# Feed-forward weight rounding in portions inside the expert stage, routed weights spread unit by unit

### What does this kernel compute?

```python
# L0 ffn: sigmoid router, top 2 of 8 experts, and a shared expert
scores = sigmoid(xt @ gate_w.T); top_scores, sel = top_k(scores, 2)
routed_x = xt[token_idx] * slot_scores          # the weight scales the input
out_r += silu(routed_x @ w1[e].T) * (routed_x @ w3[e].T) @ w2[e].T * mask
out = silu(xt @ sw1.T) * (xt @ sw3.T) @ sw2.T + out_r
# L1 attention: 32 heads of 8, rotary positions, softmax, out projection + bout
# L1 ffn: both matmuls with operands rounded to float8 (e4m3)
scale_w = max(max(abs(w)) / 448, 1e-6);  w8 = (w / scale_w).astype(float8_e4m3fn)
h = square(relu(fp8_matmul(x, w_fc)));   out = fp8_matmul(h, w_proj)
```

### Which lines change?

In the expert stage the raw feed-forward weights are loaded behind the expert weights, and VectorE takes their maxima and rounds them in portions, one behind each unit's product. The routed weights are split into three bfloat16 parts and transposed once; a selecting matmul and a ScalarE copy then spread one expert's weights for one unit. The shared expert, which needs no routed weight, comes first in each half; the up projections of units 0 and 1 stand ahead of the transposes. The sums of four token tiles stand in two PSUM banks, which are zeroed by matmuls. In the attention the maxima, scales and roundings are gone, and the bias adds stand in steps 2 to 5. In the feed-forward layer ScalarE forms two scaled squares for each block (the second one larger by 2^20), and VectorE rounds in three passes where there were four. The hidden query and key buffers of the layer behind it stand in `XT`.

```diff
-    r = router_room(g, room, E)
+    sc, sig, rank, c, res = (room.take(NT * 8) for _ in range(5))
+    eq, gt = room.take(NT, 8, 8), room.take(NT, 8, 8)
+    parts, sel = room.take(NT, 96, dt=BF16), room.take(8, P, dt=BF16)
+    cT, zeros = room.take(TOK, dt=BF16, rows=96), room.take(HALF, dt=BF16)
+    cb = room.take(2, HALF)
...
+    last.at = 14336
+    raw8 = last.take(4, TOK)
+    g.f1_w8 = w8 = raw8.rearrange("p a b -> p (a b)")[:, 0:2 * TOK].bitcast(BF16)
...
+        sp.dma_start(raw8[:, 0:2], d["f1_fc"].rearrange("p k n -> p (k n)")).then_inc(s["f1_weights"], 16)
+        sp.dma_start(raw8[:, 2:4], d["f1_proj"].rearrange("p f n -> p (f n)")).then_inc(s["f1_weights"], 16)
+
+    def gpsimd(pool):
+        pool.memset(zeros, 0.0).then_inc(s["f0_made"], 1)
+        pool.memset(parts, 0.0).then_inc(s["f0_made"], 1)
+        for m in range(3):
+            pool.wait_ge(s["f0_made"], m + 2)
+            pool.tensor_copy(sel[32 * m:32 * m + 32], g.ident[32 * m:32 * m + 32, 32 * m:32 * m + 8]
+                             .unsqueeze(2).to_broadcast([32, 8, P])).then_inc(s["f0_made"], 1)
+        pool.wait_ge(s["f1_wmax"], 1)
+        pool.partition_all_reduce(f1.allmax[:, 1:3], f1.amax[:, 1:3], P, bass.bass_isa.ReduceOp.max).then_inc(s["f1_allmax"], 1)
+
+    def unit_of(k):
+        half, e = k // E, (k - 1) % E
+        return half, E - 1 if k % E == 0 else k % E - 1
+
+    def routed(k):
+        half, e = unit_of(k)
+        return 8 * half + e
...
     def tensor(pe):
-        def down(half, e):
-            pe.wait_ge(s["f0_h"], half * E + e + 1)
+        pe.wait_ge(s["f0_weights"], 64)
+        pe.wait_ge(s["xt_ready"], xt_done)
+        for t in range(NT):
+            for kt in range(KD):
+                ins = pe.matmul(g.ps[:, 3 * HALF + t * 8:3 * HALF + (t + 1) * 8], g.XT[:, kt, t * P:(t + 1) * P],
+                                w_gate[:, kt, :], start=(kt == 0), stop=(kt == KD - 1))
+        ins.then_inc(s["f0_logits"], 1)
+        up(pe, 0)
+        up(pe, 1)
+        pe.wait_ge(s["f0_made"], 5)
+        pe.wait_ge(s["f0_parts"], 1)
+        for t in range(NT):
+            ins = pe.transpose(g.bank(2, rows=96).bitcast(BF16)[:, t * P:(t + 1) * P], parts[:, t, :], g.identb)
+        ins.then_inc(s["f0_cT_psum"], 1)
+
+        def spread(k):
+            n = routed(k)
+            half, e = unit_of(k)
+            if n == 0:
+                pe.wait_ge(s["f0_cT"], 1)
+            if n >= 2:
+                pe.wait_ge(s["f0_cb"], n - 1)
+            pe.matmul(g.bank(2 + n % 2), sel[0:96, e, :], cT[:, half * HALF:(half + 1) * HALF], start=True, stop=True)\
+              .then_inc(s["f0_cb_psum"], 1)
+
+        def down(k):
+            half, e = unit_of(k)
+            pe.wait_ge(s["f0_h"], k + 1)
             for t in range(4):
-                ins = pe.matmul(g.bank(t, D), hT[:, (half * E + e) % 2, t * P:(t + 1) * P], w_down[:, e, :],
-                                start=(e == 0), stop=(e == E - 1))
+                ins = pe.matmul(g.ps[:, t * D:(t + 1) * D], hT[:, k % 2, t * P:(t + 1) * P], w_down[:, e, :],
+                                start=False, stop=False, skip_group_check=True)
             ins.then_inc(s["f0_down"], 1)
 
-        pe.wait_ge(s["f0_cb"], 16)
-        for half in range(2):
-            for e in range(E):
-                if e + 1 < E:
-                    up(pe, half, e + 1)
-                elif half == 0:
-                    up(pe, 1, 0)
-                if e == 0:
-                    pe.wait_ge(s["f0_sum_free"], half + 1)
-                down(half, e)
+        for k in range(2 * E):
+            if 0 < k < 2 * E - 1:
+                if (k + 1) % E:
+                    spread(k + 1)
+                up(pe, k + 1)
+            if k % E == 0:
+                pe.wait_ge(s["f0_sum_free"], k // E + 1)
+                for bank in range(2):
+                    pe.matmul(g.bank(bank), g.identb, zeros, start=True, stop=True)
+            down(k)
+            if k == 0:
+                spread(1)
...
     def scalar(act):
-        for half in range(2):
-            for e in range(E):
-                q = (half * E + e) % 2
-                act.wait_ge(s["f0_gc"], half * E + e + 1)
-                act.activation(th[:, q], gc[:, q], ACT.Tanh, scale=0.5).then_inc(s["f0_th"], 1)
+        act.wait_ge(s["f0_logits"], 1)
+        act.activation(sig, g.ps[:, 3 * HALF:3 * HALF + NT * 8], ACT.Exp, scale=-1.0).then_inc(s["f0_exp"], 1)
+        for k in range(2 * E):
+            if k == 1:
+                act.wait_ge(s["f0_cT_psum"], 1)
+                act.copy(cT, g.bank(2, rows=96).bitcast(BF16)).then_inc(s["f0_cT"], 1)
+            if k % E:
+                n = routed(k)
+                act.wait_ge(s["f0_cb_psum"], n + 1)
+                act.wait_ge(s["f0_read"], k)
+                act.copy(cb[:, n % 2], g.bank(2 + n % 2)).then_inc(s["f0_cb"], 1)
+            act.wait_ge(s["f0_gc"], k + 1)
+            act.activation(th[:, k % 2], gc[:, k % 2], ACT.Tanh, scale=0.5).then_inc(s["f0_th"], 1)
 
     def vector(dve):
         step = g.dve_steps
-        step(dve.memset(r.cb[:, E - 1, :], 1.0))
-        dve.wait_ge(s["f0_cb"], 16)
+
+        def round_weights(k):
+            t, phase = divmod(k - 6, 3)
+            t1, t2 = tmp[:, 0], tmp[:, 1]
+            if k < 4:
+                if k == 0:
+                    dve.wait_ge(s["f1_weights"], 32)
+                step(dve.tensor_reduce(parts_max[:, k:k + 1], raw8[:, k, :], AX.X, ALU.max, apply_absolute_value=True))
+                if k == 3:
+                    dve.tensor_reduce(f1.amax[:, 1:3], parts_max.rearrange("p (a b) -> p a b", b=2), AX.X, ALU.max).then_inc(s["f1_wmax"], 1)
+            elif k == 5:
+                dve.wait_ge(s["f1_allmax"], 1)
+                step(dve.tensor_scalar(f1.scale[:, 1:3], f1.allmax[:, 1:3], 1 / FP8_MAX, 1e-6, ALU.mult, ALU.max))
+                step(dve.reciprocal(f1.inv[:, 1:3], f1.scale[:, 1:3]))
+            elif k >= 6 and phase == 0:
+                step(dve.tensor_scalar(t1, raw8[:, t, :], f1.inv[:, 1 + t // 2:2 + t // 2], None, ALU.mult))
+                step(dve.tensor_scalar(t2.bitcast(U32), t1.bitcast(U32), 0x7F800000, None, ALU.bitwise_and))
+            elif k >= 6 and phase == 1:
+                step(dve.tensor_scalar(t2, t2, LOW, 1.5 * 2 ** 20, ALU.max, ALU.mult))
+                step(dve.tensor_tensor(t1, t1, t2, ALU.add))
+            elif k >= 6:
+                step(dve.tensor_tensor(w8[:, t * TOK:(t + 1) * TOK], t1, t2, ALU.subtract))
...
+        step(dve.scalar_tensor_tensor(c, rank, 1.5, sc, ALU.is_lt, ALU.mult))
+        dve.wait_ge(s["f0_made"], 5)
+        part = lambda m: parts[:, :, 32 * m:32 * m + 8]
+        step(dve.tensor_copy(part(0), t3(c)))
+        step(dve.tensor_tensor(t3(res), t3(c), part(0), ALU.subtract))
+        step(dve.tensor_copy(part(1), t3(res)))
+        dve.tensor_tensor(part(2), t3(res), part(1), ALU.subtract).then_inc(s["f0_parts"], 1)
...
+                if k % E == 0:
+                    dve.tensor_copy(gc[:, q], g.bank(4 + 2 * q)).then_inc(s["f0_gc"], 1)
+                    dve.tensor_scalar(uc[:, q], g.bank(5 + 2 * q), 0.5, None, ALU.mult).then_inc(s["f0_read"], 1)
+                else:
+                    n = routed(k)
+                    dve.wait_ge(s["f0_cb"], n + 1)
+                    dve.tensor_tensor(gc[:, q], g.bank(4 + 2 * q), cb[:, n % 2], ALU.mult).then_inc(s["f0_gc"], 1)
+                    dve.scalar_tensor_tensor(uc[:, q], g.bank(5 + 2 * q), 0.5, cb[:, n % 2], ALU.mult, ALU.mult).then_inc(s["f0_read"], 1)
                 dve.wait_ge(s["f0_th"], k + 1)
                 step(dve.scalar_tensor_tensor(tt[:, q], th[:, q], 1.0, gc[:, q], ALU.add, ALU.mult))
                 dve.wait_ge(s["f0_down"], k + 1)
                 ins = dve.tensor_tensor(hT[:, q], tt[:, q], uc[:, q], ALU.mult)
                 ins.then_inc(s["f0_h"], 1)
+                round_weights(k)
...
-        dve.wait_ge(s["f1_weights"], 32)
-        for k in range(2):
-            ins = dve.tensor_reduce(f1.amax[:, 1 + k:2 + k], raw8[:, k * KD * 4 * D:(k + 1) * KD * 4 * D], AX.X, ALU.max,
-                                    apply_absolute_value=True)
-        ins.then_inc(s["f1_wmax"], 1)
-
-        def weight_scales():
-            dve.wait_ge(s["f1_allmax"], 1)
-            step(dve.tensor_scalar(f1.scale[:, 1:3], f1.allmax[:, 1:3], 1 / FP8_MAX, 1e-6, ALU.mult, ALU.max))
-            step(dve.reciprocal(f1.inv[:, 1:3], f1.scale[:, 1:3]))
-            step(dve.tensor_copy(f1.inv_w.rearrange("p (a b) -> p a b", b=2), f1.inv[:, 1:3].unsqueeze(2).to_broadcast([P, 2, 2])))
-
-        def round_weights(t):
-            part = slice(t * TOK, (t + 1) * TOK)
-            step(quantise(dve, step, w8[:, part], raw8[:, part], f1.inv_w[:, t:t + 1], tmp[:, 0:TOK], tmp[:, TOK:]))
...
-            if n == 1:
-                weight_scales()
+            if 2 <= n < 2 + B:
+                k = n - 2
```

(96 more changed lines are left out.)

5 lines of the change are left out of this document (removed).

### What does the profiler show before the change?

How to read it: one execution, slowest core, us unless ns; L and a number is a source line. 1 busy time by engine, 2 the same in 40 slices (tenths; PEclk the granted TensorE clock), 3 DMA queues, 4 the chain that set the end, 5 groups by cost and what they waited for, 6 DMA issues and landing times.

```text
span 1841.1 us, 24122 instructions
## 1 busy us (share of the span) xinstructions
PE 1443.3 (78%) x7605; PEld 1023.8 (56%) x7611; DVE 1047.8 (57%) x2145; ACT 706.1 (38%) x1793; POOL 245.6 (13%) x343
## 2 busy tenths in 40 slices
PE   6888699768974558978987299737888888779998
PEld 3444465534432335665756299726777777555554
DVE  6899645786675957474565222244555555634444
ACT  4555121257753624343343022125555555321110
POOL 2122100110000002112020300043222222000000
PEclk9899799868987679999989599958999999979999
DMA  3322200200000010000010578531111110100100
GB/s 130 114 91 83 109 1 1 66 2 4 4 4 3 0 63 1 29 1 29 0 65 0 213 275 308 176 99 66 57 57 57 63 62 28 43 0 28 40 33 23
DMA packets 38180, 111.94 MB, mean 61 GB/s; under 512 B 4840, under 2 KB 18992, under 8 KB 32864
## 3 DMA queue, kind: packets, MB, share of 16 engines
q1 hardware_dynamic: 36576, 106.84, 16.5%
q0 software_dynamic: 1536, 4.20, 0.7%
HBM read 84.87 MB, written 26.15 MB: 60 GB/s over the span
## 4 chain that ended last, share of the span: by engine, by line
PE 55%; DVE 21%; issue 8%; ACT 7%; POOL 5%; DMA 1%; DVEq 1%; POOLq 0%; ACTq 0%; SPq 0%
PE psum L1813 5%; PE psum L2384 5%; DVE roomA L556 4%; PE psum L2393 3%; PE psum L721 3%; PE psum L1513 3%; PE psum L1567 3%; PE psum L2130 3%; ACT roomA L2152 2%; PE psum L1822 2%; PE psum L2065 2%; PE psum L936 2%; PE psum L2103 2%; PE psum L2362 2%; POOL roomA L108 2%
## 5 line engine op out<-in xcount | busy, mean ns | idle before, releaser
L2168 ACT ACTIVATE roomA<-psum,roomA 128x256 f32<-128x256 f32 x128 | 59.9, 477 | 117.7 <-DVE roomA L2228 117.7
L1168 DVE TENSOR_REDUCE roomB<-psum 128x2 f32<-128x512 f32 x128 | 83.8, 688 | 36.2 <-PE psum L936 35.2
L2384 PE MATMUL psum<-roomA,roomB 128*128 128x512 f32 (+1 forms) x192 | 86.3, 599 | 0.0
L1919 DVE SCALAR_TENSOR_TENSOR roomA<-roomA,psum 128x512 f32<-128x512 f32 x23 | 15.9, 690 | 119.9 <-ACT roomA L1856 119.9
L2433 ACT ACTIVATE roomA<-psum 48x512 f32<-48x512 f32 (+1 forms) x32 | 19.0, 595 | 163.3 <-PE psum L2384 163.3
L1590 ACT ACTIVATE roomA<-psum,roomA 128x128 f32<-128x128 f32 (+1 forms) x128 | 52.7, 417 | 72.9 <-DVE roomA L1631 72.9
L1487 POOL TENSOR_TENSOR roomA<-roomA 128x1024 f32<-128x1024 f32 x20 | 47.0, 2349 | 240.8 <-DVE roomA L1624 240.8
L2091 PE MATMUL psum<-own,roomA 128*128 128x128 f32 x256 | 41.7, 288 | 42.9 <-ACT roomA L2176 42.9
L2103 PE MATMUL psum<-roomA 128*128 128x256 f32 x256 | 70.3, 399 | 4.5 <-DVE roomA L2240 4.4
L1513 PE MATMUL psum<-own,roomB 128*128 128x512 f32 x160 | 72.7, 606 | 1.2 <-DVE own L254 1.1
L556 DVE TENSOR_TENSOR_SCAN roomA<-roomA 128x1024 f32<-128x1024 f32 x32 | 73.1, 2284 | 0.0
(11 more groups left out here) (413 smaller groups left out, 3597.6 us busy)
## 6 DMA issues: line engine op xcount, KB each, us to landing
roomB<-m_w_dram SPq DMA_DIRECT2D x12, 1536.0 KB, 7.9
roomA<-m_w_dram SPq DMA_DIRECT2D x11, 1536.0 KB
a_kv_ready<-roomB SPq DMA_DIRECT2D x32, 512.0 KB, 3.1
roomA<-a_kv_ready SPq DMA_DIRECT2D x8, 1024.0 KB, 4.8
roomA<-a_kv_ready SPq DMA_DIRECT2D x16, 512.0 KB, 3.7
roomB<-f_w_dram SPq DMA_DIRECT2D x8, 752.0 KB, 4.3
roomB<-a_w_dram SPq DMA_DIRECT2D x4, 1280.0 KB, 5.9
m_rows<-roomA SPq DMA_DIRECT2D x1, 2944.0 KB, 10.1
```

Of the source, the lines that this page charges most:

```text
L1168: dve.tensor_reduce(maxneg[:, hp // 8, :, m, hp % 8], g.bank(m).rearrange("p (q k) -> p q k", k=S), AX.X, ALU.max, negate=True).then_inc(s ...
L2384: ins = pe.matmul(g.bank(bank, rows=m), gu[:, kt, at:at + m], xg[:, q, kt, half * HALF:(half + 1) * HALF], start=(kt == 0), stop=(kt == KD ...
```

### What were the times without the change?

| what | before |
|---|---|
| median of 3 runs | 1841.94 us (1841.6 to 1846.01) |
| the profiled execution: its own time, its span | 1842.98 us, 1841.1 us |
| busy in the span: TensorE, VectorE, ScalarE, GpSimd | 78%, 57%, 38%, 13% |
| mean granted TensorE clock | 0.894 |

### What did the forecast say?

TensorE was taken to bound the expert stage, with VectorE work on the attention's chain and pacing the feed-forward blocks. Savings of 9.6 + 4.1 + 9 + 5.5 = 28 us gave 1814 us, range 1805 to 1826.

### What happened to the run time?

The kernel now needs 1.6% less time.

The changed kernel takes 1814.84 us (median of 4 runs, 1813.24 to 1816.05) against 1842.59 us before on the same chip (1841.6 to 1846.01): 27.75 us less, a ratio of 0.9843 (95% interval 0.9826 to 0.986). The forecast was 1814. The profiled execution took 1816.05 us, its span is 1814.3 us, its mean granted TensorE clock 0.898 (0.894 before).

A forecast was written before the change was run, and what follows sets the result against it.

The forecast's parts named there:

- The expert stage's term, 9.6 us: Expert stage: dropping the 14.6 us spreading block and 0.6 us eviction, less 5.6 us of new work, saves about 9.6 us.
- TensorE set the pace: Expert stage: TensorE's 3.43 us up-projection plus 1.73 us down-projection per unit bound it; VectorE's four passes hide behind.
- units are moved and not removed: Expert stage: unit 1's up-projection and unit 0's down-projection run while routing finishes, but their work remains.
- The portions are hidden: Expert stage: rounding portions of 1.2 to 1.9 us make VectorE about 4.8 us against TensorE's 5.4, so stay hidden.
- The feared case: Expert stage: portions put up-projection, VectorE and down-projection in series; 18 units lose 50 us, about 1864 us; slower 0.02.
- The attention's first term, 4.1 us: Attention's start: 4.48 us of maxima and about 0.6 us of scales go; moved bias adds give some 1 us back.
- The attention's last steps, 9 us: Attention's end: without 11.5 us of VectorE roundings and bias adds, TensorE's scores, weighting and output projections close up, 9 us.
- The feed-forward layer's term, 5.5 us: Feed-forward stage: eight blocks each lose one 0.694 us pass, fused passes still cost 1.225 us, ScalarE stays hidden; 5.5 us.

### Why the total was right and two of its terms were not

**The main cause.** The kernel went from 1842.59 to 1814.84 us, most of all because the block of 128 small matmuls that spread the routed weights ahead of the first unit is off TensorE's path. From unit 0's up projection to the last sum the expert stage takes 103.9 us in place of 114.6. With the old spreading put back into the changed kernel it took 114.8 us and the kernel 1830.93 us; with the new one alone in the kernel before it took 103.1 us. Brought to the same mean granted clock (0.894, by 1.07 us per 0.001), called equal clock from here on, that is 11.4 us of time one way and 8.9 us the other.

**The expert stage's term, 9.6 us, was somewhat small.** The forecast took away 15.2 us (the block and an eviction of 0.6 us) and gave back 5.6 us. TensorE set the pace, as the forecast said. The stretch got 10.8 us shorter, so 4.4 us came back: the eight transposes took 0.45 us where about 1.0 was assumed, the zeroing at the half's boundary fell into a wait, and a spreading matmul took 0.22 us. That units are moved and not removed held: the up projections take 3.44 us each as before. Part of the 10.8 us hangs on the clock. Four kernels with the new spreading whose logits ran at a granted clock of 0.50, as in the kernel before, have 103.1 to 103.3 us for the stretch, 11.3 to 11.5 us less than before. Ahead of the units, the norm got 0.8 us longer by GpSimd's new casts (last section), which no term had.

**The portions are hidden, as forecast.** With the roundings put back into the attention, VectorE had 17.4 us less work in the expert stage, and the units took 103.12 us; with the portions in, at the same clock of the first up projections, 103.25 and 103.29 us. So the portions cost some 0.15 us. The feared case, product and projections in series, did not come: the chain leaves TensorE (for VectorE and ScalarE) only at the end of each half, and does so in the kernel before too. Even behind a portion of 1.9 us VectorE still waits for the next up projection (start us, us, what, in brackets the idle time before and its releaser):

```profile
304.83 0.69 DVE L751 TENSOR_SCALAR roomA<-roomA 128x1024 f32<-128x1024 f32 x1
305.55 1.23 DVE L752 TENSOR_TENSOR roomA<-roomA 128x1024 f32<-128x1024 f32 x1
307.49 0.69 DVE L787 TENSOR_TENSOR roomA<-psum,roomA 128x512 f32<-128x512 f32 x1 [0.71 <-PE psum L665]
```

**The attention's first term, 4.1 us, was wrong; about 0.2 us of it was there.** The forecast added 4.48 us of maxima and 0.6 us of scales and took off 1 us for the moved bias adds. The step that failed is to take the 4.48 us of the maxima, which stood on the chain, for their full length. The chain names the work that ended last, not by how much. ScalarE's copies and TensorE's transposes and scores ran beside the maxima and ended only 1.1 us before them. Without the maxima these ended last, and the stretch from the memset ahead of them to the attention's first maximum went from 5.46 us to 4.51 us. With two maxima put back there, it took 5.57 us. So the maxima were worth 1.0 to 1.1 us. The scales were worth nothing, since they did not stand on the chain. In the kernel before VectorE waits for TensorE right behind them (start us, us, what, in brackets the idle time before and its releaser):

```profile
395.61 0.17 DVE L1159 COPY own<-own 128x4 f32<-128x4 f32 x1
396.18 1.29 DVE L1168 TENSOR_REDUCE roomB<-psum 128x2 f32<-128x512 f32 x2 [0.41 <-PE psum L936]
```

From the first maximum to the first exponential it took 24.2 us with the scales (kernel before) and 24.2 without them (changed kernel with late bias adds), both at a granted clock of 0.50. The bias adds in steps 2 to 5 took 0.8 us: 25.0 us for the same stretch. What was left for this term is 1.0 minus 0.8 us.

**The attention's last steps, 9 us, were mis-sized.** The forecast read 11.5 us of VectorE's chain, two roundings and two bias adds, and counted 9 us as gained. The stretch from the last maximum to the last sum went from 42.1 us to 34.4, 7.7 us. The kernel before has (us from the span's start; length of the stretch; busy time and number of instructions of TensorE, its weight loads, VectorE, ScalarE and GpSimd; granted clock, DMA share, GB/s)

```profile
523.40:565.50 42.10, 28.16 (x221) 14.84 (x218) 27.61 (x43) 16.75 (x20) 0.00 (x0) 0.84 0.01 2
```

The granted clock in the stretch went from 0.84 to 0.90, so not all of the 7.7 us is VectorE's. Without roundings the stretch was measured at three clocks: 34.4 us at 0.90, 33.1 at 0.95, 32.1 and 32.0 at 1.00. Carried on in a straight line to 0.84 this gives about 35.8 us (an estimate), so the change is worth about 6.3 us at the clock of the kernel before. With the four roundings alone put back the stretch took 37.5 us at 0.95, 4.4 us more than without them at that clock. The bias adds, put back late without the roundings, did not lengthen it (32.0 us against 32.1 at 1.00). In the kernel before two of them, 0.61 and 0.70 us, stood with the roundings on the chain, and what they cost there is not shown by itself.

**The feed-forward layer's term, 5.5 us, was right.** 3.85 us a block became 3.12, the layer lost 5.3 us in all (its first weights landed 0.6 us later: a DMA wait of 2.48 us against 1.84), and with four passes put back the kernel took 1822.45 us, 6.7 us more at equal clock. The missing pass took 694 ns, and the fused ones 1225 ns, as their predecessors did. The Trainium skill says in VectorE: DVE Perf Modes, section "Mode 2×_2P", that VectorE gives two results a cycle where a single tensor source lies in SBUF, and that an operation with two tensor sources cannot do this. The f32 pass with one source took 694 ns here and those with two 1225 ns, 1.77 times as long: the trace agrees as to which is faster.

**How the total still came out.** The measured 1814.84 us is close to the forecast 1814 partly by luck: the work taken away is worth some 22 to 25 us, not 28, and the rest is clock. By the levels at equal clock it is 22.5 us, give or take 1.6. Stage by stage at like clock, with the estimate of 6.3 us in it, it is 10.6 us in the expert stage (11.4 less 0.8), 0.2 in the attention's first steps, 6.3 in its last and 5.3 in the feed-forward layer, 22.4 us. Run against run, it is 23.6 us (1813.24 against 1836.87 at a clock of 0.900) and 24.9 us (1815.19 against 1840.07 at 0.897), the two of before being from another chip than those of the changed kernel. Three parts undone one by one, spreading, roundings and the fourth pass, gave 11.4, 5.9 and 6.7 us, 24.0 in sum.

The rest of the measured 27.75 us goes with the clock. The changed kernel's four runs had 0.897 to 0.900. The one run of the kernel before on the same chip whose clock is known had 0.894, and the 21 on all chips had 0.892 on average. In the profiled execution the attention gave 9.8 us in place of 13.1, and the expert stage 12.3 in place of 9.6. Of these 12.3 us, 2.3 came because the untouched logits got a higher clock (6.99 us before, 4.72 after), and 0.6 of that was lost again in the two up projections behind them (9.30 us, against 8.70 to 8.76 where the logits took 6.97). So terms that were too high in the attention were made good in part by a small gain in the expert stage and for the most part by a clock that no term had. Whether the change itself brings the higher clock, or these four runs drew it, stays open: the kernel with late bias adds, nearly the same work, had 0.888 to 0.903.

### What carries over to other kernels?

A row on the chain of waits is worth at most its length; ask what the other engines do beside it, and when they would be done without it. Here 4.48 us were worth 1.0, and 0.6 us of scales beside the chain nothing. Pieces of work for an engine with idle time cost next to nothing in a stage that another engine sets the pace of, if each piece stands behind the product that this other engine waits for and is shorter than the idle time (here pieces of up to 1.9 us beside 2.8 us of own work in a unit of 5.4, for 0.15 us in all). And where TensorE bounds much of a kernel, compare runs at equal granted clock before believing a difference of a few microseconds.

### What did the runs show that was not expected?

**The time of one kernel moves with the granted clock by as much as 18 us.** The kernel with late bias adds took 1809.51 us at a mean granted clock of 0.903, 1817.76 at 0.895 and 1826.51 and 1827.32 at 0.888. Over all kernels it is about 1.07 us per 0.001. The router's 32 logit matmuls show it in small: 6.99 us at a granted clock of 0.50 (the 1.2 GHz level) in the kernel before, 4.72 at 0.76 after, 4.03 at 0.91 with the old spreading put back, 6.97 at 0.50 with the four passes put back, for the same work behind the same idle stretch. Before each of them TensorE did 16 transposes in 3.65 us, after some 8 us of waiting. The Trainium skill says in TensorE: Matmul & The Clock Gate, Part 1, that the number of slow matmuls in one kernel changes from run to run with the phase of the clock gate. These rows agree in that the same work was granted different clocks; what decides it no run here shows.

**GpSimd held VectorE up in the norm.** The timeline of the kernel after at the start of the expert stage:

```profile
210.34 3.23 POOL L647 CAST roomA<-own 32x1024 bf16<-32x1024 f32 x3
...
212.59 1.01 DVE L190 TENSOR_SCALAR own<-own 128x8 f32<-128x8 f32 x1
213.63 0.17 DVE L191 TENSOR_SCALAR own<-own 128x8 int32<-128x8 int32 x1
```

An operation on 128x8 values that took 0.17 us before takes 1.01 us and ends at 213.60, just when the last cast ends (210.34 + 3.23). The six kernels with these casts all have it at 1.00 to 1.01 us, the two without them at 0.17. From the norm's start to the logits it is 12.2 us, and 11.4 us with the old spreading put back, which has no such casts: 0.8 us. The Trainium skill says in SBUF — State Buffer, section "Who interferes with whom", that a VectorE `tensor_scalar` in a two-port mode and a GpSimd instruction block one another, and that the one issued first keeps the ports for its whole length; the row agrees.
